# Two-hop graph network on one core: statistics of x made per loaded piece, the nodes' own terms kept in SBUF, edge arrays loaded later

## The chip, the core and the metric

The kernel runs on one core of a Trainium2 chip. The metric is the device time of one execution in microseconds (us). The engines are named as the profile names them: PE (TensorE), DVE (VectorE), ACT (ScalarE), POOL (GpSimd), SP (SyncE, which here only issues DMAs). Each engine works its instructions off in the order in which they stand, and waits on semaphores.

## What is computed

There are 12,500 nodes with 128 features and 212,500 edges sorted by target. A typed message pass is followed by a two-hop, degree-normalised propagation; both have a layer norm and a relu ahead of them.

```python
h = maximum(layernorm(x), 0)
m = where(edge_type == 0, h[src] @ W_data.T + b_data, h[src] @ W_control.T + b_control)
x = x + relu(segment_sum(m, dst) + (h @ W_self.T + b_self))     # the last bracket: the nodes' own terms
h = maximum(layernorm(x), 0)
d = rsqrt(degree); y = h; out = h
for _ in range(2):
    y = segment_sum(y[src] * (d[src] * d[dst])[:, None], dst)
    out = out + y
return x + out / 3
```

## The kernel before

Nodes lie in 98 blocks of 128. **The opening** loads x into SBUF (`x_all`, lines 511 to 520) in five pieces (`LOADS`) of 20 blocks, the last of 18, then the three edge arrays (lines 522 to 524). DVE makes the layer norm's statistics: one `bn_stats` per block as each piece lands (lines 1065 to 1068), and, when all five are measured, one chain of six small instructions over all 98 columns (`variances`, lines 1074 to 1082), a square root on ACT (line 773), and a reciprocal and a product on DVE (lines 1086 and 1087) that give each row's scale and bias.

**The pair loop** then works off 49 pairs of blocks. For pair i, ACT makes h with two activations (`make_h`, line 777), PE transposes it (`turn_h`, line 861), ACT copies the transpose to SBUF (`copy_h`, line 791), PE multiplies it with three weights (`type_h`, line 869: two message types and the own term, 384 columns a block), DVE adds the biases out of PSUM (`add_biases`, line 1095), and SP stores the two types to `typed_table` (line 530) and the own term to `own_rows` (line 532) in DRAM. The written order on ACT is: h of pair i+1, copy of pair i. On PE it is: transpose of pair i+1, products of pair i. So both are one pair ahead, and the products of two pairs fit in PSUM. POOL meanwhile casts the edge arrays to float and combines source and type (lines 692 to 703); from pair `EDGE_STEP` on, PE, DVE and SP also transpose and store the edges' indices.

**The gathers.** When all pairs are stored and the indices made (lines 713 to 715), POOL fetches message rows with one indirect DMA for each 128 edges (`gather`, line 709), eight in a group, four groups in a ring. PE sums a group by target with a one-hot matrix (line 904), DVE adds it up. There are 208 groups in the first pass and 107 in each of two hops. In the first pass, each 512 finished nodes are a batch: DVE's `finish` (line 1216) adds the own term, which SP has loaded back from `own_rows` into `own_in` (line 566), and normalises; beside that, dense 0/1 "strips" are built from cells of edge pairs, which POOL fetches per batch (`gather_cells`, line 748). In the hops PE also multiplies the strips with a table (line 1012).

Of the kernel before, what the change touches and what calls it, by code (L numbers as in the profile page):

```python
# [5 lines left out]
P = 128  # L6
# [5 lines left out]
NODE_BLOCKS = 4  # L12
# [3 lines left out]
MESSAGES = 4  # L16
KINDS = 3
LOADS = 5
EDGE_STEP = 24
# [16 lines left out]
CELL_END = 206  # L36
XIN = 3
# [28 lines left out]
def gnn_kernel(nc, x, src, dst, edge_type, w_data, b_data, w_control, b_control, w_self, b_self, out):  # L66
# [125 lines left out]
    with ExitStack() as ctx:  # L192
# [31 lines left out]

        x_all = region(real_blocks * P, start=0)
# [10 lines left out]
        below, above = src_f[:, 0:groups], src_f[:, groups:2 * groups]  # L236

        quad_hot = [region(QUAD * real_blocks * CELL // 2, BF16, start=0).rearrange("p (w n) -> p w n", w=QUAD)]
# [3 lines left out]
        cell_low = region(DENSE_TILES * CELLS)  # L242
        cell_key = region(DENSE_TILES * CELLS)
# [40 lines left out]
        cell_first = sbuf("cell_first", [2, 1], I32)  # L284
# [16 lines left out]
        messages = [flat[:, 4 * PAIR_NODES + n * PAIR * KINDS * P:4 * PAIR_NODES + (n + 1) * PAIR * KINDS * P]  # L301
# [40 lines left out]
        message_ready = semaphore("message_ready")  # L342
        message_stored = semaphores("message_stored", MESSAGES)

# [120 lines left out]
        TURN, PLACE, FETCH, CELLS_TURN = 2, 4, 10, 12  # L465
# [4 lines left out]
        assert all(event_slot(s) + CELLS_TURN + 1 <= slot_of_quad(s * NODE_BLOCKS * QUADS) for s in range(DENSE_BATCHES))  # L470

        def small_reads(slot, kind):

            now = (slot, (TURN, PLACE, CELLS_TURN).index(kind))
            return [sum((event_slot(s) + later, n) < now for s in range(total if later == TURN else DENSE_BATCHES))
                    for n, later in enumerate((TURN, PLACE, CELLS_TURN))]
# [8 lines left out]
        def edge_round(i):  # L485

            n = i - (EDGE_STEP + 2)
            return n if 0 <= n < 2 * rounds else None

# [7 lines left out]
        def _(sp):  # L497
# [23 lines left out]
            sp.wait_ge(padded_edges, 3)  # L521
            edges(raw_src, src, src_in)
            edges(raw_type, edge_type, type_in)
            edges(raw_dst, dst, dst_in)

            both_types = typed_table.rearrange("(b p k) f -> p b (k f)", p=P, k=2)
            by_block = own_rows.rearrange("(b p) f -> p b f", p=P)
            for i in range(pairs):
                sp.wait_ge(message_ready, i + 1)
                sp.dma_start(both_types[:, i * PAIR:(i + 1) * PAIR, :], messages[i % MESSAGES][:, :, 0:2 * P]  # L530
                             ).then_inc(message_stored[i % MESSAGES], 16)
                sp.dma_start(by_block[:, i * PAIR:(i + 1) * PAIR, :], messages[i % MESSAGES][:, :, 2 * P:3 * P]
                             ).then_inc(message_stored[i % MESSAGES], 16)
# [15 lines left out]
            def load_nodes(n, k, s, before):  # L549
# [6 lines left out]
                if k == 0:  # L556
# [3 lines left out]
                    if s == total - 1:  # L560
                        sp.dma_start(xin[0:tail, place, (whole - first) * P:(whole - first + 1) * P], x[whole * P:n_nodes, :]
                                     ).then_inc(xin_in[place], 16)
                    if n >= 2:
# [36 lines left out]
            with sp.If(flag > 0):  # L600
                for k in range(HOPS + 1):
                    for s in range(total):
                        load_nodes(k * total + s, k, s, (k - 1) * total + s)
# [3 lines left out]
            with sp.Else():  # L607
# [21 lines left out]
                def load_event(k, n, s):  # L629
                    load_nodes(n, k, s, event_of[k - 1][s] if k else None)  # L630
# [34 lines left out]
        def _(pool):  # L665
# [47 lines left out]
            for i in range(MESSAGES):  # L713
                pool.wait_ge(message_stored[i], 32 * count_of(pairs, MESSAGES, i))
# [24 lines left out]
            with pool.Else():  # L739
# [3 lines left out]
                def gather_cells(s):  # L743
                    pool.wait_ge(pairs_stored, 16)
                    pool.wait_ge(cells_placed, s + 1)
                    if s >= 2:
# [3 lines left out]
                        in_offset=bass.IndirectOffsetOnAxis(ap=cell_first[:, s % 2, :], axis=0)).then_inc(cells_in[s % 2], 16)  # L750
# [15 lines left out]
        def _(act):  # L766
# [5 lines left out]
            act.wait_ge(variance_ready, 1)  # L772
            act.activation(spread, spread, ACT.Sqrt).then_inc(spread_ready, 1)
# [676 lines left out]
```

## Time and profile before

| | before |
|---|---|
| median of 3 runs | 4424.83 us (4423.72 to 4427.59) |
| the profiled execution, device time | 4424.5 us |
| span of the profiled execution | 4422.7 us |
| busy in the span | PE 78%, POOL 73%, DVE 41%, ACT 18% |
| opening, pair loop | 0 to about 36.7 us, to about 121 us |
| POOL's gathers | 123.68 us to the end |

Busy shares are of the span. A row of the timeline gives start, duration, engine, line, operation, output and inputs, a count where equal instructions in a row are merged, and in brackets how long the engine had been idle and what released it. "PEclk" is the clock granted to TensorE as a share of 2.4 GHz. A line marked SPq is SP's issue of a DMA, not its transfer.

### The profile page before, as it was taken

The numbers are of one execution on the slowest core, as the hardware profiler recorded it, in microseconds if no ns is written. First come the engines' busy times: TensorE is split into PE (matmuls) and PEld (weight loads), VectorE is DVE, ScalarE is ACT, GpSimd is POOL, SyncE is SP. The second block draws the span as 40 slices with busy tenths as digits, with TensorE's granted clock in tenths as the row PEclk, the third lists the DMA queues.
The fourth block names the chain that finished last, engine by engine and source line by source line (L and its number), as shares of the span: only waits on it lengthen the run. The fifth ranks groups of instructions, "written<-read, shape, count | busy, mean of one in ns | idle before, by whom it ended". The sixth has DMA issues, their size and how long they took to land.

```text
span 4422.7 us, 53716 instructions
## 1 busy us (share of the span) xinstructions
PE 3438.3 (78%) x20277; PEld 2342.9 (53%) x20277; DVE 1818.2 (41%) x3080; ACT 783.3 (18%) x1908; POOL 3249.8 (73%) x3452
## 2 busy tenths in 40 slices
PE   6446676676666666666659999999976999999996
PEld 4344444444444444444436666666654666666665
DVE  6314666666676667667621222122121111111111
ACT  4002333333343333333310000000000000000000
POOL 2677777777777777777767777777776777777776
PEclk9555666666666676666669999999987999999997
DMA  7323454444444444444476766767657666666663
GB/s 231 89 66 95 140 179 147 142 158 154 154 166 151 146 137 161 153 153 166 155 262 226 249 234 230 240 229 236 230 159 268 228 230 224 214 225 216 212 225 95
DMA packets 349931, 815.68 MB, mean 184 GB/s; under 512 B 64454, under 2 KB 261585, under 8 KB 318947
## 3 DMA queue, kind: packets, MB, share of 16 engines
q1 hardware_dynamic: 240483, 589.33, 37.4%
q0 software_dynamic: 108320, 222.45, 17.6%
q8 instruction: 164, 2.69, 0.2%
q14 instruction: 100, 0.82, 0.1%
q10 hardware_dynamic: 864, 0.39, 0.0%
HBM read 585.17 MB, written 226.75 MB: 184 GB/s over the span
## 4 chain that ended last, share of the span: by engine, by line
POOL 64%; issue 21%; PE 10%; DMA 3%; SPq 1%; DVE 1%; ACT 0%; POOLq 0%; DVEq 0%
POOL rows L709 64%; PE wide L1012 5%; PE sums_bank L904 2%; PE wide L869 1%; DMA rows<-typed_table,index 1%; SPq L617 1%; DMA big<-parts 1%; DMA rows<-hop_table,index 1%; DVE big L1062 0%; SPq L626 0%; DMA big<-in_x 0%; POOL big L748 0%; PE turned_bank L861 0%; PE sums_bank L861 0%; PE sums_bank L912 0%
## 5 line engine op out<-in xcount | busy, mean ns | idle before, releaser
L709 POOL DMA_INDIRECT rows<-hop_table,index x1706 | 1624.6, 952 | 553.1 <-issue 517.5
L709 POOL DMA_INDIRECT rows<-typed_table,index x1661 | 1589.3, 957 | 581.1 <-issue 504.0
L904 PE MATMUL sums_bank<-hot,rows 128*128 128x80 f32 x6734 | 1089.7, 331 | 705.5 <-DMA rows<-typed_table,index 533.3
L1012 PE MATMUL wide<-big 128*128 128x384 bf16 x9408 | 1586.9, 329 | 26.2 <-DMA big<-parts 26.2
L904 PEld LDWEIGHTS sums_bank<-hot,rows 128*128 128x128 f32 x6734 | 1055.9, 245 | 769.5 <-issue 737.1
L1012 PEld LDWEIGHTS wide<-big 128*128 128x128 bf16 x9408 | 929.9, 100 | 627.2 <-DMA big<-parts 30.7
L1322 DVE TENSOR_TENSOR sums<-sums_bank,sums 128x80 f32 x422 | 100.9, 239 | 1864.3 <-PE sums_bank L904 1312.2
L833 ACT CAST big<-wide 128x392 bf16<-128x392 f32 x1536 | 621.0, 513 | 1153.4 <-PE wide L975 1153.3
L975 PE MATMUL wide<-big 128*128 128x392 bf16 x1536 | 539.7, 440 | 182.7 <-DVE big L1358 145.0
L1358 DVE TENSOR_TENSOR big<-count_up,big 128x1568 bf16<-128x1568 f32 x384 | 681.1, 1774 | 0.0
L975 PEld LDWEIGHTS wide<-big 128*128 128x128 bf16 x1536 | 144.2, 107 | 545.2 <-ACT big L833 271.3
L1307 DVE TENSOR_TENSOR hot<-count_up,local 128x640 f32<-128x640 f32 x422 | 340.9, 808 | 0.3
L1355 DVE TENSOR_TENSOR big<-count_up,big 128x512 bf16<-128x512 f32 x384 | 259.7, 676 | 84.5 <-PE wide L975 83.4
L811 ACT CAST split<-scaled 128x512 bf16<-128x512 f32 (+1 forms) x50 | 30.5, 610 | 1055.5 <-DVE scaled L1243 1055.5
L1386 DVE TENSOR_REDUCE own_in<-wide 128x128 f32<-128x384 f32 x96 | 53.5, 557 | 320.4 <-PE wide L1012 320.3
L912 PE MATMUL sums_bank<-hot,one_short 128*1 128x80 bf16 x1661 | 129.5, 243 | 0.0
L912 PEld LDWEIGHTS sums_bank<-hot,one_short 128*1 128x1 bf16 x1661 | 89.7, 103 | 26.1
L869 PE MATMUL wide<-w_all,rows 128*128 128x384 f32 x196 | 73.5, 500 | 0.0
L1095 DVE TENSOR_TENSOR rows<-wide,b_all 128x768 f32<-128x768 f32 x49 | 46.9, 957 | 30.8 <-PE wide L869 30.8
L1243 DVE TENSOR_TENSOR scaled<-fresh,inv 128x512 f32<-128x512 f32 (+1 forms) x50 | 34.1, 683 | 36.8 <-ACT fresh L777 34.6
L803 ACT ACTIVATE batch_spread<-batch_spread 128x8 f32<-128x8 f32 x25 | 6.2, 249 | 240.1 <-DVE batch_spread L1082 240.1
L1254 DVE TENSOR_TENSOR split<-left,split 128x512 bf16<-128x512 f32 (+1 forms) x50 | 34.1, 681 | 33.8 <-ACT split L813 33.8
(138 smaller groups left out, 877.5 us busy)
## 6 DMA issues: line engine op xcount, KB each, us to landing
big<-strips SPq DMA_DIRECT2D x192, 1568.0 KB
strips<-big SPq DMA_DIRECT2D x48, 3136.0 KB
rows<-hop_table,index POOLq DMA_INDIRECT x1706
rows<-typed_table,index POOLq DMA_INDIRECT x1661
parts<-split SPq DMA_DIRECT2D x50, 384.0 KB, 6.1
big<-parts SPq DMA_DIRECT2D x14, 1344.0 KB, 14.4
hop_table<-scaled SPq DMA_DIRECT2D x50, 256.0 KB, 8.2
resid<-xin SPq DMA_DIRECT2D x50, 256.0 KB, 8.5
```

What stands on the lines that cost most here:

```text
L709: pool.indirect_dma_start(out=rows[:, o % RING, c, :], out_offset=None, in_=tables[k], in_offset=bass.IndirectOffsetOnAxis(ap=index[:, chu ...
L833: act.copy(strip_ring[tile % 2][:, :, w * CELL:(w + 1) * CELL], wide[:, nth % CELL_BANKS, 0:real_blocks * CELL].rearrange("p (b n) -> p b ...
L869: last = pe.matmul(wide[:, i % 2 * PAIR + b, 0:KINDS * P], normed_t[i % 2][:, b * P:(b + 1) * P], w_all[:, :], start=True, stop=True)
L904: last = pe.matmul(sums_bank[:, bank, 0:columns], rows[:, slot, c, :], hots[:, c, :], start=(c == 0), stop=(c == size - 1))
L912: last = pe.matmul(sums_bank[0:1, bank, P:P + columns], one_short[:, 0:1], upper, start=(c == 0), stop=(c == size - 1))
L975: pe.matmul(wide[:, nth % CELL_BANKS, 0:real_blocks * CELL], quad_low[quad % 2][:, w, :], quad_hot[quad % 2][:, w, :], start=True, stop=Tr ...
L1012: last = pe.matmul(wide[:, nth % 4, 0:SPLITS * P], strip_ring[tile % 2][:, b, :], table_parts[:, b, :], start=(b == 0), stop=(b == real_bl ...
L1307: dve.tensor_tensor(hot[:, slot, :, :], counting(CHUNKS, WINDOW), local[:, group * CHUNKS:(group + 1) * CHUNKS].unsqueeze(2).to_broadcast( ...
L1322: last = dve.tensor_tensor(into, sums_bank[:, o % 2, 0:WINDOW], into, ALU.add)
L1355: dve.tensor_tensor(quad_low[place], counting(QUAD, P), cell_low[:, cells].unsqueeze(2).to_broadcast([P, QUAD, P]), ALU.is_equal)
L1358: dve.tensor_tensor(quad_hot[place], counting(QUAD, columns), cell_key[:, cells].unsqueeze(2).to_broadcast([P, QUAD, columns]), ALU.is_equ ...
L1386: dve.tensor_reduce(own_in[:, q % 2, b * P:(b + 1) * P], wide[:, nth % 4, 0:SPLITS * P].rearrange("p (n f) -> p f n", n=SPLITS), AX_X, ALU.add
```

## The change

- **Pieces.** `measure_load(n)` does the `bn_stats` and the six-instruction chain for one piece; `root(n)` is that piece's square root on ACT; `scale_load(n)` the reciprocal and the product. Piece 0 is done ahead of the pair loop. Piece n (1 to 4) is measured in the loop, behind the bias addition of pair 10n - 6 (4, 14, 24, 34), its root stands on ACT behind the copy of the same pair, and its scales are made behind the bias addition of the next pair.
- **Own terms.** The bias addition is two instructions: the two types go to `messages` (now six buffers, not four), the own term goes into `x_all`, in place of that pair's x. `own_rows` is no longer stored, and `finish` reads the own term from `x_all` (a branch for uneven inputs, not taken here, still stores and loads it).
- **Edges** are loaded behind the stores of pairs 3, 6 and 9, and their later steps begin at pair 30, not 24.
- **Cells** are fetched just ahead of the strips that need them, into room for 3 batches, since `x_all` now stays occupied through the first pass.

```diff
-MESSAGES = 4
+MESSAGES = 6
-EDGE_STEP = 24
+EDGE_STEP = 30
+MEASURE_AHEAD = 6
+EDGE_LOADS = (3, 6, 9)
...
+        fetch_slot = [max(event_slot(s) + FETCH, first_quad_slot(s) - CELLS_AHEAD) for s in range(DENSE_BATCHES)]
+        cells_turn_slot = [slot + CELLS_TURN for slot in fetch_slot]
...
+        def measured_behind(i):
+
+            n = (i + MEASURE_AHEAD) * PAIR // load
+            return n if n < LOADS and (i + MEASURE_AHEAD) * PAIR % load == 0 else None
...
-                sp.dma_start(by_block[:, i * PAIR:(i + 1) * PAIR, :], messages[i % MESSAGES][:, :, 2 * P:3 * P]
-                             ).then_inc(message_stored[i % MESSAGES], 16)
+                if i == EDGE_LOADS[0]:
+                    sp.wait_ge(padded_edges, 3)
+                    edges(raw_src, src, src_in)
...
-                        if event_slot(s) + FETCH == o:
+                        if fetch_slot[s] == o:
                             gather_cells(s)
...
-            act.wait_ge(variance_ready, 1)
-            act.activation(spread, spread, ACT.Sqrt).then_inc(spread_ready, 1)
+            def root(n):
+                blocks = blocks_of_load(n)
+                act.wait_ge(variance_ready, n + 1)
+                act.activation(spread[:, blocks], spread[:, blocks], ACT.Sqrt).then_inc(spread_ready, 1)
...
+            root(0)
             act.wait_ge(norm_ready, 1)
             make_h(0)
             for i in range(pairs):
                 if i + 1 < pairs:
+                    if load_of_pair(i + 1) > load_of_pair(i):
+                        act.wait_ge(norm_ready, load_of_pair(i + 1) + 1)
                     make_h(i + 1)
                 copy_h(i)
+                if measured_behind(i):
+                    root(measured_behind(i))
...
-                    pe.wait_ge(message_ready, i - 1)
+                    pe.wait_ge(own_ready, i - 1)
...
+                made = wide[:, i % 2 * PAIR:(i % 2 + 1) * PAIR, 0:KINDS * P]
+                dve.tensor_tensor(messages[i % MESSAGES], made[:, :, 0:2 * P], biases[:, :, 0:2 * P], ALU.add).then_inc(message_ready, 1)
+                dve.tensor_tensor(in_blocks(x_all[:, i * PAIR_NODES:(i + 1) * PAIR_NODES], PAIR), made[:, :, 2 * P:3 * P],
+                                  biases[:, :, 2 * P:3 * P], ALU.add).then_inc(own_ready, 1)
...
+            measure_load(0)
+            scale_load(0)
+            dve.wait_ge(weights_turned, 1)
+            dve.tensor_copy(w_all[:, :], turned[:, 0:KINDS * P]).then_inc(weights_copied, 1)
             for i in range(pairs):
                 add_biases(i)
+                if measured_behind(i):
+                    measure_load(measured_behind(i))
+                if i and measured_behind(i - 1):
+                    scale_load(measured_behind(i - 1))
...
-                    dve.wait_ge(own_rows_in[n % 2], 16 * (n // 2 + 1))
-                    dve.tensor_tensor(fresh[:, 0:columns], source, own_in[:, n % 2, 0:columns], ALU.add).then_inc(fresh_made, 1)
+                    if own is None:
+                        dve.wait_ge(own_rows_in[n % 2], 16 * (n // 2 + 1))
+                        own = own_in[:, n % 2, 0:columns]
+                    dve.tensor_tensor(fresh[:, 0:columns], source, own, ALU.add).then_inc(fresh_made, 1)
```

How the instructions stand is shown for two engines, before and after in turn. Line numbers of the changed kernel are its own: its L1108 is `bn_stats` (before L1062), L1112 to L1119 the chain of variances (L1075 to L1082), L1131 and L1132 reciprocal and product, L1142 and L1143 the two halves of the bias addition (L1095), L815 the square root, L819 `make_h`, L833 `copy_h`.

DVE before, from the last piece's landing to the first bias additions:

```order
L1062 BN_STATS big<-big 128x6 [waits x_in4]
L1062 BN_STATS big<-big 128x6 x17
L1071 COPY w_all<-turned_bank 128x384 [waits weights_turned]
L1075 TENSOR_TENSOR big<-big 128x98 [waits x_measured]
L1076 TENSOR_TENSOR big<-big 128x98
L1077 TENSOR_TENSOR big<-big 128x98
L1078 SCALAR_TENSOR_TENSOR big<-big 128x98 [waits step]
L1080 SCALAR_TENSOR_TENSOR big<-big 128x98 [waits step]
L1082 TENSOR_SCALAR big<-big 128x98 [waits step]
L1086 RECIPROCAL big<-big 128x98 [waits spread_ready]
L1087 SCALAR_TENSOR_TENSOR big<-big 128x98 [waits step]
L1095 TENSOR_TENSOR rows<-wide,b_all 128x768 [waits typed_summed] x4
```

DVE after, from the own term of pair 4 to the messages of pair 5 in the pair loop:

```order
L1143 TENSOR_TENSOR big<-wide,b_all 128x256
L1108 BN_STATS big<-big 128x6 [waits x_in1]
L1108 BN_STATS big<-big 128x6 x19
L1112 TENSOR_TENSOR big<-big 128x20 [waits x_measured]
L1113 TENSOR_TENSOR big<-big 128x20
L1114 TENSOR_TENSOR big<-big 128x20
L1115 SCALAR_TENSOR_TENSOR big<-big 128x20 [waits step]
L1117 SCALAR_TENSOR_TENSOR big<-big 128x20 [waits step]
L1119 TENSOR_SCALAR big<-big 128x20 [waits step]
L1142 TENSOR_TENSOR rows<-wide,b_all 128x512 [waits typed_summed]
```

The chain that stood once ahead of the loop now stands, for a fifth of the columns each time, between two pairs' bias additions.

ACT before, around the copy of pair 4 (a copy, then the two activations of h of pair 6, then the copy of pair 5):

```order
L791 COPY rows<-turned_bank 128x256 [waits h_turned,typed_summed]
L777 ACTIVATE rows<-big 128x128 [waits h_turned]
L777 ACTIVATE rows<-big 128x128
L791 COPY rows<-sums_bank 128x256 [waits h_turned,typed_summed]
L777 ACTIVATE rows<-big 128x128 [waits h_turned]
```

ACT after, at the same place:

```order
L833 COPY rows<-turned_bank 128x256 [waits h_turned,typed_summed]
L815 ACTIVATE big<-big 128x20 [waits variance_ready]
L819 ACTIVATE rows<-big 128x128 [waits h_turned]
L819 ACTIVATE rows<-big 128x128
L833 COPY rows<-sums_bank 128x256 [waits h_turned,typed_summed]
```

The square root of the next piece now stands between the copy of pair 4 and h of pair 6, and waits for DVE's chain.

## Rows read from the trace of the kernel before

**Rows 1.** The page's costliest groups: count, busy us, mean ns, idle before.

```profile
L709 POOL DMA_INDIRECT rows<-hop_table,index x1706 | 1624.6, 952 | 553.1 <-issue 517.5
L709 POOL DMA_INDIRECT rows<-typed_table,index x1661 | 1589.3, 957 | 581.1 <-issue 504.0
```

**Rows 2.** POOL's waits, whole span: us in total, times, longest us.

```profile
POOL rows L709 <- DMA own_rows<-rows: 75.2, 1, 75.2
POOL rows L709 <- DMA hop_table<-scaled: 33.8, 2, 22.6
POOL rows L709 <- PE sums_bank L912: 1.8, 6, 0.3
```

**Rows 3.** Timeline, end of the pair loop and POOL's first gather.

```profile
119.82 0.96 DVE L1095 TENSOR_TENSOR rows<-wide,b_all 128x768 f32<-128x768 f32 x1 [0.33 <-PE wide L869]
...
121.21 0.49 SPq L532 DMA_DIRECT2D own_rows<-rows  x1
...
123.68 1.46 POOL L709 DMA_INDIRECT rows<-typed_table,index  x1 [75.19 <-DMA own_rows<-rows]
```

**Rows 4.** Timeline of the opening: statistics, variances, square root, first h.

```profile
9.65 3.96 DVE L1062 BATCH_NORM_STATS2 big<-big 128x6 f32<-128x128 f32 x20 [7.02 <-DMA big<-in_x]
...
31.57 0.32 DVE L1075 TENSOR_TENSOR big<-big 128x98 f32<-128x98 f32 x1
...
32.39 1.52 DVE L1078 SCALAR_TENSOR_TENSOR big<-big 128x98 f32<-128x98 f32 x1
...
34.49 0.28 ACT L773 ACTIVATE big<-big 128x98 f32<-128x98 f32 x1 [29.08 <-DVE big L1082]
...
36.66 1.65 ACT L777 ACTIVATE rows<-big 128x128 f32<-128x128 f32 x4 [1.89 <-DVE big L1087]
```

**Rows 5.** Timeline of the pair loop: its first products, and one steady pair.

```profile
38.84 2.89 PE L869 MATMUL wide<-w_all,rows 128*128 128x384 f32 x4
...
41.95 2.34 PE L869 MATMUL wide<-w_all,rows 128*128 128x384 f32 x4
...
44.35 1.13 PE L869 MATMUL wide<-w_all,rows 128*128 128x384 f32 x3
...
45.86 1.46 PE L869 MATMUL wide<-w_all,rows 128*128 128x384 f32 x4
...
46.39 0.88 ACT L777 ACTIVATE rows<-big 128x128 f32<-128x128 f32 x2
...
47.16 0.38 PE L861 MATMUL sums_bank<-identity,rows 128*128 128x128 f32 x2
...
47.36 0.96 DVE L1095 TENSOR_TENSOR rows<-wide,b_all 128x768 f32<-128x768 f32 x1 [0.55 <-PE wide L869]
```

**Rows 6.** Timeline, one batch's `finish`: the same chain over 4 columns.

```profile
522.54 0.17 DVE L1075 TENSOR_TENSOR batch_means<-batch_bn 128x4 f32<-128x4 f32 x1
...
523.28 0.39 DVE L1082 TENSOR_SCALAR batch_spread<-batch_squares 128x4 f32<-128x4 f32 x1
...
526.71 1.65 ACT L777 ACTIVATE fresh<-xin,batch_shift,batch_rstd 128x128 f32<-128x128 f32 x4 [0.49 <-DVE batch_shift L1227]
```

**Rows 7.** Timeline of PE in a hop, before and after an idle stretch.

```profile
2840.07 8.13 PE L1012 MATMUL wide<-big 128*128 128x384 bf16 x49
...
3118.93 3.47 PE L904 MATMUL sums_bank<-hot,rows 128*128 128x80 f32 x16 [4.62 <-DMA rows<-hop_table,index]
3122.19 9.99 PE L1012 MATMUL wide<-big 128*128 128x384 bf16 x49
3132.02 1.91 PE L904 MATMUL sums_bank<-hot,rows 128*128 128x80 f32 x16
```

**Rows 8.** Table by stretch: busy PE, PEld, DVE, ACT, POOL; PEclk; DMA share; GB/s.

```profile
3118.00:3124.00 6.00, 5.07 (x22) 4.20 (x23) 0.97 (x2) 0.00 (x0) 4.48 (x6) 0.60 0.19 53
```

**Rows 9.** Timeline of POOL on the edge arrays.

```profile
36.49 4.42 POOL L699 TENSOR_SCALAR big<-big 128x1664 f32<-128x1664 f32 x1
...
40.99 3.71 POOL L701 TENSOR_TENSOR big<-big 128x1664 f32<-128x1664 f32 x1
```

More of the change, by code:

```diff
@@ L36 @@
 CELL_END = 206
+CELL_BATCHES = 3
 XIN = 3
@@ L236, in gnn_kernel @@
         below, above = src_f[:, 0:groups], src_f[:, groups:2 * groups]
-        quad_hot = [region(QUAD * real_blocks * CELL // 2, BF16, start=0).rearrange("p (w n) -> p w n", w=QUAD)]
+        steps_up = src_f[:, 2 * groups:2 * groups + pair_chunks]
+        inside = type_f
+        rises = pair_tile.rearrange("p c n -> p (c n)")[:, 0:pair_chunks]
+        assert 2 * groups + pair_chunks <= chunks
+        quad_hot = [region(QUAD * real_blocks * CELL // 2, BF16, start=real_blocks * P).rearrange("p (w n) -> p w n", w=QUAD)]
         quad_hot += [region(QUAD * real_blocks * CELL // 2, BF16).rearrange("p (w n) -> p w n", w=QUAD)]
         quad_low = [region(QUAD * P // 2, BF16).rearrange("p (w n) -> p w n", w=QUAD) for _ in range(2)]
-        cell_low = region(DENSE_TILES * CELLS)
-        cell_key = region(DENSE_TILES * CELLS)
+        cell_low = region(CELL_BATCHES * P)
+        cell_key = region(CELL_BATCHES * P)
         cell_rows = [region(2 * P).rearrange("p (e n) -> p e n", n=2) for _ in range(2)]
@@ L547, in _, with load_nodes @@
                          pair_tile.rearrange("p (k e) n -> p k (e n)", k=PAIR_TILES)).then_inc(pairs_stored, 16)
-            def load_nodes(n, k, s, before):
+            def load_nodes(n, k, s, before, own):
                 place = n % XIN
@@ L562, in load_nodes @@
                                      ).then_inc(xin_in[place], 16)
+                    if not own:
+                        return
                     if n >= 2:
@@ L1063, in measure @@
                 return last
-            for n in range(LOADS):
-                dve.wait_ge(x_in[n], 16 * (1 + (n == LOADS - 1)))
-                first, end = n * load, min((n + 1) * load, real_blocks)
-                measure(bn[:, first:end, :], x_all[:, first * P:end * P], end - first).then_inc(x_measured, 1)
-            dve.wait_ge(weights_turned, 1)
-            dve.tensor_copy(w_all[:, :], turned[:, 0:KINDS * P]).then_inc(weights_copied, 1)
-            dve.wait_ge(x_measured, LOADS)
             def variances(statistics, mean, difference, square, into, ready, wait):
@@ L1082, in variances, with measure_load, scale_load @@
                 dve.tensor_scalar(into, square, EPS, None, ALU.add).then_inc(ready, 1)
-            variances(bn, means, skew, squares, spread, variance_ready, done)
-            dve.wait_ge(spread_ready, 1)
-            done(dve.reciprocal(rstd, spread))
-            dve.scalar_tensor_tensor(out=shift, in0=means, scalar=-0.5, in1=rstd, op0=ALU.mult, op1=ALU.mult).then_inc(norm_ready, 1)
+            def measure_load(n):
+                blocks = blocks_of_load(n)
+                dve.wait_ge(x_in[n], 16 * (1 + (n == LOADS - 1)))
+                measure(bn[:, blocks, :], x_all[:, blocks.start * P:blocks.stop * P], blocks.stop - blocks.start).then_inc(x_measured, 1)
+                dve.wait_ge(x_measured, n + 1)
+                variances(bn[:, blocks, :], means[:, blocks], skew[:, blocks], squares[:, blocks], spread[:, blocks], variance_ready, done)
+            def scale_load(n):
+                blocks = blocks_of_load(n)
+                dve.wait_ge(spread_ready, n + 1)
+                done(dve.reciprocal(rstd[:, blocks], spread[:, blocks]))
+                dve.scalar_tensor_tensor(out=shift[:, blocks], in0=means[:, blocks], scalar=-0.5, in1=rstd[:, blocks],
+                                         op0=ALU.mult, op1=ALU.mult).then_inc(norm_ready, 1)
             biases = b_all[:, :].unsqueeze(1).to_broadcast([P, PAIR, KINDS * P])
@@ L1187, in take_degrees, with finish @@
                 dve.tensor_scalar(spread_now[:, 1, :], degree, 1.0, None, ALU.max).then_inc(degree_read, 1)
-            def finish(n, k, s, source, turn, splits):
+            def finish(n, k, s, source, turn, splits, own=None):
                 blocks = held(s)
@@ L1416, in _ @@
                             if k == 0:
-                                take_degrees(s, min(s, DENSE_BATCHES))
+                                take_degrees(s, sum(place_slot[b] < i for b in range(DENSE_BATCHES)))
                             if is_dense(k, s):
```

94 lines of the change are left out of this document (53 added, 41 removed).

## The prediction

> **What bounds the kernel now.** I read the costliest groups first, then what POOL waits for, then the timeline of the opening. POOL's gathers are 3367 instructions of about 0.95 us, each followed by a gap of about 0.3 us that waits for nothing the profile shows [rows 1]; (1624.6 + 1589.3 + 553.1 + 581.1) is 4348 us with every wait in it. Between its first gather at 123.68 us [rows 3] and the end, POOL really stops for 33.8 us alone, at the two changes from one table to the next; PE is named as releaser a few times, for no more than the usual 0.3 us [rows 2]. So from 123.68 us on the time is POOL's, and the one large wait in it is the first: 75.2 us for the last store of the pair loop [rows 2]. **The question is when POOL's first gather starts; a shift of it goes one to one into the end.** What the change does to the first pass (no loads of own terms, less DMA traffic, later cell fetches) is worth nothing unless POOL starts to wait there.
>
> **What the opening looks like.** The first piece is there at 9.65 us and its 20 statistics take 3.96 us. The chain over all columns starts only at 31.57 us, and the first h at 36.66 us [rows 4]. The loop then runs at PE's pace: from 44.35 to 45.86 us one pair takes 1.51 us, while DVE works 0.96 us of it and is idle 0.55 us [rows 5].
>
> **The start of the loop, gained.** After the change the chain needs piece 0 alone. Its statistics end at 9.65 + 3.96 = 13.6 us. The chain over 98 columns took 34.49 - 31.57 = 2.9 us, of which one product took 1.52 us [rows 4]; over 4 columns it took 523.67 - 522.54 = 1.1 us [rows 6]. 20 columns are near the small one: 1.1 us. The root is 0.3 us; reciprocal and product took 1.89 us for 98 columns [rows 4], 0.49 us for 4 [rows 6]; I take 0.6 us. With 0.1 us between engines, h starts at 15.7 us, not 36.66: **-21.0 us** (by the 98-column times -18).
>
> **The pieces inside the loop, paid.** DVE's order shows the chain between the bias additions of pairs 4 and 5, and ACT's order the root between the copy of pair 4 and h of pair 6. ACT works in order, so while the root waits for DVE, h of pair 6 and the copy of pair 5 wait behind it; PE has pair 4's products left to do and then nothing, since both its next transpose and its next products need ACT. DVE in turn measures only behind the bias addition of pair 4, so nothing of it overlaps PE. Counted from the end of pair 4's products: bias addition 1.0 us (0.96 us in one piece [rows 5]; in two pieces a little more), 20 statistics 4.0 us, chain 1.1 us, root 0.3 us, two activations of h 0.88 us [rows 5], five hand-overs of about 0.05 us: 7.5 us until PE's next transpose. In the steady loop that transpose starts 0.16 us before the products end (47.16 against 45.86 + 1.46 us [rows 5]). So PE stands 7.65 us for each of pieces 1 to 3, and 7.25 us for piece 4 with its 18 blocks: 30.2 us. At pair 34 PE can turn some edge tiles meanwhile, about 0.5 us. **+29.7 us.** The name "ahead" promises that the scales are ready well before they are used, and they are, four pairs early; the price is not in the scales but in the engine that waits for them in line.
>
> **PE slow after each stop, paid.** At the loop's start, after long idling, the first two pairs take 5.51 us to the third (44.35 - 38.84) where steady ones take 3.02 us: 2.5 us lost [rows 5]. In a hop, after 4.62 us without work, 16 matmuls took 3.47 us and the next 49 took 9.99 us, against 1.91 and 8.13 us on either side: 3.4 us lost [rows 7], with a mean granted clock of 0.60 there [rows 8], so partly the lower level of 1.2 GHz. A stop of 7.6 us is longer than that one, so each of four is priced at the loop's own 2.5 us (bounds 0 and 3.4): **+10 us** (0 to 13.6).
>
> **The edge work, moved beside the chains.** Before, POOL's casts ran beside bias additions, which have one input in PSUM; those took 0.96 us all along. One product of the chain, with both inputs in SBUF, took 1.52 us beside a POOL cast, where its successors took a quarter of a microsecond: about 1.3 us of waiting [rows 4]. After the change the last array is issued behind pair 9, by my times at 47 us; as before, some 6 us later its cast starts, and POOL is then busy until about 67 us, with instructions of 4.42, 3.71 and again 3.7 us [rows 9]. Piece 2's chain starts at 58 us, inside that. If its first instruction waits for the one then running, that is 1 us; if its instructions take turns with POOL's, up to 9 us, the rest of POOL's work. I take **+4 us** (0 to 9), nearer the single wait that the trace shows.
> The Trainium skill ("SBUF — State Buffer", Who interferes with whom) says that a VectorE instruction with two SBUF inputs and a GpSimd instruction that reads SBUF exclude each other for a whole instruction, the earlier one winning. The 1.52 us row agrees; by that rule the 1 to 9 us would be whole POOL instructions, so nearer the upper end, and the sum some 5 us more.
>
> **What ends the loop.** The last store was the own term's, issued at 121.21 us behind the types' [rows 3]. It goes, and the types are ready 0.3 us sooner, since their addition is a third shorter: **-0.8 us**. Steady pairs stay at 1.51 us: DVE's two additions of about 1.0 us fit, and PE's two pairs of room cover them; if they took over 1.5 us, each pair would cost the excess. The edges' turning keeps its cost, six pairs later, and their data lands tens of us ahead of it. Six message buffers cover stores that queue behind x.
>
> **The first pass.** SP gives up 49 stores and 25 loads. DVE's addition in `finish` has the same shape from another buffer. The 12 cell fetches stand elsewhere in POOL's order, each one gather's length as before; the semaphores they wait for are set many groups earlier. POOL does not wait for PE there now [rows 2], so faster landing gains nothing: 0 us. The cover is thin in the places where PE is named with 0.3 us; if a moved cell turn delays PE in one of them, a few us are lost; if nothing does, none can be gained. I keep 3 us either way out of the sum.
>
> **Sum.** -21.0 + 29.7 + 10 + 4 - 0.8 = +21.9 us, on the profiled execution's 4424.5 us (its span and 1.8 us around it; the median is 0.3 us above): **4446 us**. With no clock loss and no port wait it is 4432 us; with the upper bounds 4455 us.
>
> **Rivals.**
> *Hidden* (faster): statistics and chains disappear in DVE's idle 0.55 us a pair, and the earlier start is kept whole: 4424.5 - 21.8 = 4403 us. For it: the profile's DVE is idle a third of the loop, and 49 pairs of 0.55 us are 27 us of room. Against it: the chain stands in one lump of 6 us, and ACT's root in line behind it. It decides if ACT's h of pair 6 runs before the root.
> The Trainium skill ("Perfetto Trace Analysis", Optimization Strategy) says that interleaving stages with different most-contended engines can improve a kernel. By it this case would be the likely one; no row of the trace before bears it out, since it shows no interleaved chain.
> *Only DVE holds* (no change): ACT gets past the root and PE does pairs 5 and 6 out of its room; it then stands for 7.5 - 3.0 us or so, 4.2 us with the next addition, 17 us in all. With about half the clock loss and the port wait: 4424.5 - 21.8 + 17 + 5 + 4 = 4429 us. It needs another order on ACT than the one shown.
> *Clock holds*: the stops are there, but the pairs behind them run at 1.51 us: 4436 us. For it: PEclk is no record of single matmuls, and no stop of this length inside this loop exists before. Against it: the loop's first pairs and the hop's row.
> *Worse*: POOL's casts hold more than one piece's chain, or the first pass makes POOL wait: 4456 to 4465 us.
>
> **How the numbers follow.** Forecast 0.70, clock holds 0.12, only DVE holds 0.05, hidden 0.08, worse 0.05. Faster or slower means by over 0.2%, 8.8 us, about what a measurement of this kernel can tell from no change: under 4416 or over 4433.7 us. The forecast's own cases lie at 4438 to 4455 us, all slower; the clock's at 4432 to 4437, mostly slower; so slower 0.84, same 0.07, faster 0.09. The range leaves out the hidden case and the worse one: 4430 to 4456 us.
>
> **What would show it.** Right: the first h near 15.7 us; four stretches of 7 to 8 us (more at piece 2) in which PE is idle, each ended by ACT's h, and ACT's square root at the head of its waits with some 6 us each; the two pairs behind each stop near 3 us; POOL's first gather near 145 us, and from there on the same 4301 us to the end. Wrong: a loop of unbroken pairs; PE idle for under 5 us a piece; POOL's first gather under 124 us; or a new wait of POOL behind the first gather.

## The result and the profile after

| | before | after |
|---|---|---|
| median | 4424.3 us (8 runs) | 4440.7 us (8 runs, 4438.42 to 4443.41) |
| profiled execution, span | 4422.7 us | 4437.9 us |
| POOL's first gather | 123.68 us | 139.84 us |
| from there to the end of the span | 4299.0 us | 4298.1 us |

The change makes the kernel slower: the ratio is 1.0037 (1.0026 to 1.0048), +16.4 us where +21.9 was predicted. The time lies inside the predicted range, below its middle.

The first thing to read is the page's costliest groups, which answer [rows 1]:

```profile
L749 POOL DMA_INDIRECT rows<-hop_table,index x1706 | 1622.4, 951 | 553.2 <-issue 518.7 <-DMA hop_table<-scaled 33.9 <-PE sums_bank L951 0.6
L749 POOL DMA_INDIRECT rows<-typed_table,index x1661 | 1591.0, 958 | 580.8 <-issue 504.3 <-DMA typed_table<-rows 74.9 <-PE sums_bank L959 1.5
```

Counts are those of before, means and gaps differ by at most 1 ns and 0.3 us, and there is no new wait. So behind the first gather nothing has changed, and the whole difference (16.16 us) stands ahead of it. The timeline there, answering [rows 3], shows that the types' store is now the last thing that POOL waits for:

```profile
136.73 0.69 DVE L1142 TENSOR_TENSOR rows<-wide,b_all 128x512 f32<-128x512 f32 x1 [0.27 <-PE wide L916]
...
139.84 1.56 POOL L749 DMA_INDIRECT rows<-typed_table,index  x1 [74.93 <-DMA typed_table<-rows]
```

At the other end of that stretch, the timeline of the opening answers [rows 4]:

```profile
9.61 3.96 DVE L1108 BATCH_NORM_STATS2 big<-big 128x6 f32<-128x128 f32 x20 [6.99 <-DMA big<-in_x]
...
14.48 0.18 DVE L1119 TENSOR_SCALAR big<-big 128x20 f32<-128x20 f32 x1
...
15.47 1.65 ACT L819 ACTIVATE rows<-big 128x128 f32<-128x128 f32 x4 [0.56 <-DVE big L1132]
```

The first h starts at 15.47 us, 21.19 us sooner than before. So the pair loop starts 21 us sooner, and POOL's first gather comes 16 us later: between the two lie 37 us more. The waits of the first 300 us (total, times, longest) say where:

```profile
ACT big L815 <- DVE big L1119: 43.2, 5, 9.4
...
PE turned_bank L908 <- ACT rows L819: 31.5, 5, 7.2
```

ACT's square root (L815) waits five times for the chain's last instruction (L1119), and PE waits five times for ACT's h (L819); one of the five on each is the loop's start. The timeline around the first of the other four shows the whole hand-over:

```profile
25.37 1.46 PE L916 MATMUL wide<-w_all,rows 128*128 128x384 f32 x4
33.91 0.69 PE L908 MATMUL turned_bank<-identity,rows 128*128 128x128 f32 x2 [7.08 <-ACT rows L819]
34.39 2.77 PE L916 MATMUL wide<-w_all,rows 128*128 128x384 f32 x4
36.95 0.64 PE L908 MATMUL sums_bank<-identity,rows 128*128 128x128 f32 x2
...
38.98 0.38 PE L908 MATMUL turned_bank<-identity,rows 128*128 128x128 f32 x2
```

```profile
27.80 3.95 DVE L1108 BATCH_NORM_STATS2 big<-big 128x6 f32<-128x128 f32 x20
31.79 0.19 DVE L1112 TENSOR_TENSOR big<-big 128x20 f32<-128x20 f32 x1
...
32.65 0.18 DVE L1119 TENSOR_SCALAR big<-big 128x20 f32<-128x20 f32 x1
```

```profile
32.86 0.22 ACT L815 ACTIVATE big<-big 128x20 f32<-128x20 f32 x1 [8.37 <-DVE big L1119]
32.99 0.86 ACT L819 ACTIVATE rows<-big 128x128 f32<-128x128 f32 x2
```

Read it from PE's first line down: the products of pair 4 end at 26.83; DVE does that pair's additions, then 20 statistics and the chain until 32.8; ACT's root has waited 8.37 us, and h of pair 6, which needs nothing of this piece, is only made behind it; PE goes on at 33.91. The next pairs are slow as well: the transposes follow each other in 8.75, 3.04 and 2.03 us, where steady ones take 1.51. The table of stretches (columns as in [rows 8]) shows a steady one first, then the 3 us behind each stop:

```profile
22.30:25.30 3.00, 3.00 (x14) 1.84 (x13) 2.05 (x4) 1.52 (x4) 0.00 (x0) 1.00 0.94 333
33.90:37.00 3.10, 3.10 (x7) 1.78 (x8) 0.00 (x0) 2.02 (x6) 0.46 (x1) 0.50 0.00 0
...
58.40:61.50 3.10, 3.05 (x7) 1.73 (x8) 0.00 (x0) 2.07 (x6) 3.02 (x2) 0.50 0.00 0
83.70:86.80 3.10, 3.04 (x6) 1.73 (x7) 0.00 (x0) 2.08 (x7) 0.00 (x0) 0.50 0.00 0
111.20:114.60 3.40, 3.32 (x8) 2.00 (x9) 0.00 (x0) 2.10 (x7) 0.00 (x0) 0.50 0.00 0
```

After each of the four stops the granted clock is 0.50, the lower of TensorE's two levels, and the next transpose comes 3.04 to 3.25 us later, about twice the steady 1.51. Piece 2 also met POOL's edge work:

```profile
52.92 4.42 POOL L739 TENSOR_SCALAR big<-big 128x1664 f32<-128x1664 f32 x1
57.42 3.70 POOL L741 TENSOR_TENSOR big<-big 128x1664 f32<-128x1664 f32 x1
61.20 3.71 POOL L743 TENSOR_TENSOR big<-big 128x1664 f32<-128x1664 f32 x1
```

```profile
56.26 0.19 DVE L1112 TENSOR_TENSOR big<-big 128x20 f32<-128x20 f32 x1
...
57.12 0.25 DVE L1119 TENSOR_SCALAR big<-big 128x20 f32<-128x20 f32 x1
...
63.05 1.90 DVE L1132 SCALAR_TENSOR_TENSOR big<-big 128x20 f32<-128x20 f32 x1
```

The chain (56.26 to 57.37) ran unhindered, just ahead of POOL's next instruction. Only the scales' product (L1132) was caught: 1.90 us instead of 0.18, until 64.95, where POOL's instruction ends at 64.91. One pair there took 2.68 us instead of 1.51.

### The profile page after: what moved, and what is told of

It reads as the page before. It is cut to its first block, busy times and chain, and to the rows that moved or that the text cites. A ratio compares the mean times of both kernels' runs of the same rounds, so it can differ in the third digit from the quotient of the medians.

```text
span 4437.9 us, 53737 instructions
## 1 busy us (share of the span) xinstructions
PE 3455.9 (78%) x20277; PEld 2354.1 (53%) x20277; DVE 1824.9 (41%) x3161; ACT 783.3 (18%) x1912; POOL 3248.5 (73%) x3452
## 4 chain that ended last, share of the span: by engine, by line
POOL 66%; issue 21%; PE 9%; DMA 2%; DVE 1%; SPq 1%; ACT 0%; POOLq 0%; DVEq 0%; ACTq 0%
POOL rows L749 66%; PE wide L1059 5%; PE sums_bank L951 2%; PE wide L916 2%; DMA rows<-typed_table,index 1%; SPq L657 1%; DVE big L1108 0%; DMA big<-parts 0%; DMA rows<-hop_table,index 0%; SPq L666 0%; POOL big L788 0%; DMA big<-in_x 0%; PE turned_bank L908 0%; PE sums_bank L908 0%; ACT rows L819 0%
## 5 line engine op out<-in xcount | busy, mean ns | idle before, releaser
L1142 DVE TENSOR_TENSOR rows<-wide,b_all 128x512 f32<-128x512 f32 x49 | 33.8, 691 | 42.8 <-PE wide L916 42.8
```

## The experiments

Ten experiments ran, the last three of them repeats, in three groups, each group on one chip beside the kernel before (medians there: 4423.97, 4424.01 and 4426.63 us). Ratios are to that kernel. Each edit is to the changed kernel unless said otherwise.

**Root and scales three pairs later** (first group). ACT no longer meets the root while DVE is still measuring.

```diff
-                if measured_behind(i):
-                    root(measured_behind(i))
+                if i >= 3 and measured_behind(i - 3):
+                    root(measured_behind(i - 3))
...
-                if i and measured_behind(i - 1):
-                    scale_load(measured_behind(i - 1))
+                if i >= 3 and measured_behind(i - 3):
+                    scale_load(measured_behind(i - 3))
```

> The changed kernel with ACT's square root of a piece three pairs later (behind the copy of pair 7, 17, 27, 37) and DVE's scales behind the bias addition of that pair; what DVE does between two bias additions stays the same. Theory of the prediction (ACT waits in line for DVE's chain, so a stop holds 7.2 us): PE now has two more pairs to do while DVE measures, 3.0 us of each stop are gone, stops of about 4.2 us, 12 us in all: about 4429 us, if the slow pairs behind a stop stay. Rival (DVE's lump alone holds PE, ACT's order does not matter): stops of 7.2 us as in the changed kernel, 4441 us. Rival for the clock: with stops of 4 us the pairs behind them run at full speed, another 9 us less, about 4420 us.

Measured 4435.5 us, 1.0024 (1.0015 to 1.0033); the first gather is at 131.21 us. No stop is ended by ACT's h any more. In this kernel's timeline the stop at piece 2 is ended by DVE's addition:

```profile
54.13 2.90 PE L916 MATMUL wide<-w_all,rows 128*128 128x384 f32 x4 [3.90 <-DVE big L1143]
...
61.73 0.69 PE L908 MATMUL turned_bank<-identity,rows 128*128 128x128 f32 x2 [2.87 <-DVE big L1143]
```

```profile
58.37 2.38 DVE L1132 SCALAR_TENSOR_TENSOR big<-big 128x20 f32<-128x20 f32 x1
```

PE's stop is 3.8 to 3.9 us at pieces 1 to 3, not 7.1 to 7.2. So about half of each stop came from the root's place in ACT's order, and the other half is DVE's lump, which holds the bias additions that free PSUM. The stops shrank as the theory said, and the clock still drops behind one of 3.9 us (2.90 us for four products), as it had also reckoned. What the theory lacked is POOL: the scales' product, now elsewhere, waited 2.2 us for it (58.37) and held PE for another 2.87 us, with slow pairs behind that stop too. By the distances between transposes, beside those of the changed kernel, pieces 1, 3 and 4 gave back 3.3, 3.5 and 2.5 us, while piece 2 lost 1.6. (A further 1.0 us of the earlier gather is x landing sooner in that execution: its first transpose starts at 15.47 us, not 16.49.) "ACT's order" is a cause, but half of one.

**PE kept busy in the stop** (first group). PE runs 16 products that nobody reads in each of the first three stops.

```diff
                 type_h(i)
+                if measured_behind(i) and measured_behind(i) < LOADS - 1:
+                    for _ in range(16):
+                        pe.matmul(edge_bank[:, 0:2 * P], identity[:, :], w_all[:, 0:2 * P], start=True, stop=True)
```

> The changed kernel with 16 products of 128 columns by 256 without a reader on PE, written to an idle PSUM bank, right behind the products of pairs 4, 14 and 24: PE works through about 6.9 us of the first three stops. Theory (the slow pairs behind a stop are PE's clock falling while PE idles): the pairs behind these stops run at 1.5 us at once, 2.05 + 1.7 + 2.7 us = 6.5 us less, about 4434 us. Rival (they are slow because ACT, DVE and PE have to fill their pipeline again): no change, 4441 us.

Measured 4438.4 us, 1.0032 (1.002 to 1.0044), profiled at a first gather of 133.85 us: 6.0 us sooner than in the changed kernel, 1.2 of them because x landed sooner in that execution. The timeline of PE at piece 1, where the 16 products are 32 matmuls:

```profile
25.86 7.07 PE L939 MATMUL sums_bank<-w_all,identity 128*128 128x256 f32 x32
33.10 0.44 PE L908 MATMUL turned_bank<-identity,rows 128*128 128x128 f32 x2 [0.17 <-ACT rows L819]
...
34.75 0.38 PE L908 MATMUL sums_bank<-identity,rows 128*128 128x128 f32 x2
...
36.27 0.38 PE L908 MATMUL turned_bank<-identity,rows 128*128 128x128 f32 x2
```

The wait for h is as long as before (8.75 us from transpose to transpose), but the pairs behind it take 1.65 and 1.52 us: 0.15 us lost instead of 2.05. At pieces 2 and 3 it is the same (1.65 and 1.64 us for the first pair), while the fourth stop, left empty, still has 3.25 us. The table of stretches, behind the first and the fourth stop, has the clock:

```profile
33.10:36.10 3.00, 3.00 (x12) 1.95 (x13) 1.15 (x3) 2.90 (x9) 0.81 (x1) 1.00 0.00 0
106.00:109.00 3.00, 3.00 (x6) 1.72 (x7) 0.00 (x0) 2.02 (x6) 0.00 (x0) 0.50 0.00 0
```

ACT, DVE and PE start anew behind all four stops, but the pairs are slow only where PE had idled and the granted clock is 0.50; refilling the engines' line costs at most the 0.15 us. Of the 6.1 us so gained at the three pieces, 1.6 went again at piece 2, where the loop now stood differently to POOL's work (one pair of 4.27 us, where it was 2.68).

**Statistics spread over the loop** (first group). Piece 1 is measured ahead of the loop; of pieces 2 to 4, DVE does two or three blocks behind each bias addition, the chain in two halves and the scales in pairs of their own; ACT's root stands later as well.

```diff
+BLOCKS_AT = {}
+for first, counts in ((40, [(i, 2) for i in range(1, 11)]), (60, [(i, 2) for i in range(13, 23)]),
+                      (80, [(25, 3), (26, 3)] + [(i, 2) for i in range(27, 33)])):
...
+HALF_AT = {11: 2, 23: 3, 33: 4}
+REST_AT = {12: 2, 24: 3, 34: 4}
+ROOT_AT = {4: 1, 15: 2, 26: 3, 36: 4}
...
                 add_biases(i)
-                if measured_behind(i):
-                    measure_load(measured_behind(i))
+                if i in BLOCKS_AT:
+                    measure_blocks(*BLOCKS_AT[i])
+                if i in HALF_AT:
+                    half_variances(HALF_AT[i])
...
```

> The changed kernel with piece 1 measured ahead of the loop, while PE works on the first pair, and pieces 2 to 4 spread over the pairs: two (at two pairs three) statistics behind each bias addition, the chain in two halves behind two pairs, the square root on ACT and the scales some pairs later, when they no longer wait. Theory (the loss is the lump and ACT's place in line, not DVE's work as such): no stops, the start of the loop is kept whole, -21 - 0.8 - 0.8 us on the kernel before and 2 to 4 us for additions pushed late, about 4405 us. Rival (DVE has no room for this work at all: 1.10 us of additions and 0.39 us of statistics in 1.51 us): DVE becomes the bound of the loop, 0.2 us or more a pair, over 4412 us.

Measured 4407.8 us, 0.9961 (0.9947 to 0.9975): faster than before by 16 us, with the work of pieces 2 to 4 in the loop and that of piece 1 beside PE's first pair. It is 3 us above the expectation; two pairs ahead of the edge tiles still took 2.30 and 3.50 us, the longer one where DVE's product waited for POOL (last section). PE and DVE in the loop, and POOL's first gather:

```profile
29.66 1.46 PE L925 MATMUL wide<-w_all,rows 128*128 128x384 f32 x4
...
31.17 1.46 PE L925 MATMUL wide<-w_all,rows 128*128 128x384 f32 x4
```

```profile
31.23 0.69 DVE L1173 TENSOR_TENSOR rows<-wide,b_all 128x512 f32<-128x512 f32 x1
31.84 0.41 DVE L1174 TENSOR_TENSOR big<-wide,b_all 128x256 f32<-128x256 f32 x1
32.17 0.48 DVE L1117 BATCH_NORM_STATS2 big<-big 128x6 f32<-128x128 f32 x2
32.74 0.69 DVE L1173 TENSOR_TENSOR rows<-wide,b_all 128x512 f32<-128x512 f32 x1
```

```profile
107.29 1.55 POOL L758 DMA_INDIRECT rows<-typed_table,index  x1 [49.21 <-DMA typed_table<-rows]
```

Two statistics take 0.48 us, and DVE's period stays at PE's 1.51 us. So DVE's idle share of the loop was real room; what the changed kernel lacks is not time on DVE but the cutting of the work into pieces that fit into it, with nobody waiting in line for them. This run changes both at once; the late root alone is the first experiment.

**Statistics made twice** (second group): the 20 statistics of pieces 1 to 4 are repeated, all else as it is.

```diff
+                if n:
+                    done(measure(bn[:, blocks, :], x_all[:, blocks.start * P:blocks.stop * P], blocks.stop - blocks.start))
                 measure(bn[:, blocks, :], x_all[:, blocks.start * P:blocks.stop * P], blocks.stop - blocks.start).then_inc(x_measured, 1)
```

> The changed kernel with the statistics of pieces 1 to 4 made twice (the second time behind the first), so that DVE's lump is longer by 20 (18) instructions of 0.194 us and a hand-over: 4.0 us for three pieces, 3.6 us for the last. Theory (nothing of the lump overlaps PE, and POOL's first gather shifts with it one to one): stops of about 11.2 us, first gather 15.6 us later than in the changed kernel, near 155 us, time about 4456 us, with the same loss in the pairs behind a stop. Rival (part of the lump lies in PE's or POOL's slack): less than 10 us more, under 4451 us.

Measured 4462.4 us, 1.0085 (1.0071 to 1.0099): more than expected. PE's four stops are 11.07, 15.40, 11.14 and 9.89 us, against 7.08, 7.22, 7.14 and 6.28. The first of them:

```profile
39.87 0.69 PE L908 MATMUL turned_bank<-identity,rows 128*128 128x128 f32 x2 [11.07 <-ACT rows L819]
```

Three have grown by just the 3.6 to 4.0 us of work put in, so a stop is paid one to one. The second grew by 8.2 us, and DVE's timeline says why:

```profile
66.28 1.07 DVE L1112 TENSOR_TENSOR big<-big 128x20 f32<-128x20 f32 x1
...
67.59 3.56 DVE L1115 SCALAR_TENSOR_TENSOR big<-big 128x20 f32<-128x20 f32 x1
```

Moved by a few us, the chain fell into POOL's two TENSOR_TENSOR (63.60 to 67.30 and 67.37 to 71.10 us there) and waited for the end of each: 0.9 and 3.4 us. In this profiled execution x also landed 1.3 us later than in that of the changed kernel, and the gathers took 6 us longer, so the single span says less than the stops.

**Edges sooner** (second group, one run): the last edge array is loaded behind pair 7, so that POOL's work lies on piece 2's chain.

```diff
-EDGE_LOADS = (3, 6, 9)
+EDGE_LOADS = (3, 6, 7)
```

> The changed kernel with the third edge array loaded behind pair 7 instead of 9, some 3 us sooner, so that piece 2's chain on DVE falls into POOL's first addition of two arrays (3.7 us) and no longer into the end of its comparison (4.4 us). Theory (a DVE instruction with two SBUF inputs and POOL's instruction exclude each other; in the changed kernel the chain started 3.3 us behind the start of the comparison and just missed it): the chain's first instruction waits for the rest of POOL's addition, 2 to 3.5 us, and maybe another 3.7 us behind the next one; the stop at piece 2 grows by as much. Rival (POOL's arithmetic does not hold DVE's chain, as the changed kernel's profile seems to say): chain of 1.1 us, stop as before. The whole time, one look, moves by less than can be told.

One time of 4445.7 us, with the first gather at 143.97 us. POOL and DVE at piece 2, and PE's stop:

```profile
56.06 3.69 POOL L741 TENSOR_TENSOR big<-big 128x1664 f32<-128x1664 f32 x1
59.82 3.73 POOL L743 TENSOR_TENSOR big<-big 128x1664 f32<-128x1664 f32 x1
```

```profile
56.50 3.29 DVE L1112 TENSOR_TENSOR big<-big 128x20 f32<-128x20 f32 x1
...
60.03 3.55 DVE L1115 SCALAR_TENSOR_TENSOR big<-big 128x20 f32<-128x20 f32 x1
```

```profile
65.09 0.69 PE L908 MATMUL turned_bank<-identity,rows 128*128 128x128 f32 x2 [13.62 <-ACT rows L819]
```

Two of the six instructions wait for a whole POOL instruction each: L1112 ends at 59.79, POOL's first at 59.75; L1115 at 63.58, POOL's second at 63.55. The stop is 13.62 us instead of 7.22. This is the upper half of the range of the prediction's port term, and it takes little to get there: POOL's first TENSOR_TENSOR starts 0.44 us before the chain here, and 1.16 us behind its start in the changed kernel. The first gather moved by 4.1 us only, because the scales' product no longer waits and the pairs behind the third and fourth stop lose 1.5 us less. One whole time is too little for a ratio; the rows carry this point.

**Own terms and cells alone** (second group): all statistics and one chain ahead of the loop, edges early, as before the change.

```diff
-            measure_load(0)
-            scale_load(0)
+            for n in range(LOADS):
+                blocks = blocks_of_load(n)
+                dve.wait_ge(x_in[n], 16 * (1 + (n == LOADS - 1)))
+                measure(bn[:, blocks, :], x_all[:, blocks.start * P:blocks.stop * P], blocks.stop - blocks.start).then_inc(x_measured, 1)
...
+            variances(bn, means, skew, squares, spread, variance_ready, done)
...
-EDGE_STEP = 30
+EDGE_STEP = 24
```

> The changed kernel with all statistics and one chain ahead of the loop and the edges loaded behind x, as in the kernel before; the own terms in SBUF without a store, six message buffers, the cells' later fetch and the first pass are the changed kernel's. Theory (these parts move only the last store of the loop): first gather 0.8 us sooner than in the kernel before, 122.9 us, time 4423 us, no difference that the measurement shows. Rival (fewer stores and loads relieve the DMA queues and POOL's gathers run faster, or the moved cells make POOL wait): 5 us or more to either side.

Measured 4424.8 us, 1.0002 (0.9993 to 1.0011), with the first gather at 122.29 us. Saved stores and loads, the halved bias addition and the later cell fetches are worth nothing measurable, that is at most 5 us by the interval; the 16 us belong to the statistics in the loop and the edges loaded later, which this kernel takes back together.

**Spread, with edges and turning later** (second group): the spread kernel with its second edge array loaded behind pair 5, its third behind pair 11, and edge steps from pair 36.

```diff
-EDGE_LOADS = (3, 6, 9)
-EDGE_STEP = 30
+EDGE_LOADS = (3, 5, 11)
+EDGE_STEP = 36
```

> The spread version with the edge arrays loaded behind pairs 3, 5 and 11 and the edges' later steps from pair 36 on, so that POOL's casts miss piece 2's chain and scales, and the turning of edges no longer shares its pairs with statistics. Theory: the 0.8 us and 2.0 us that DVE waited for POOL there and about 2 us of the crowded pairs go: first gather near 103 us, about 4403 us. Rival (POOL's work then meets piece 3's chain instead): no gain, 4408 us.

Measured 4406.2 us, 0.9961 (0.9947 to 0.9974), the same as the spread kernel within the intervals; the profiled first gather is 3 us sooner (104.24 us). The expected 4403 us did not come, nor did its rival's 4408. Its median is the lowest here, but neither it nor either of the two edits is shown to gain anything over the spread kernel.

**The three again, on one chip** (third group): the changed kernel itself, the late root and the busy PE, unedited.

> The changed kernel itself, run beside the next two on one chip, so that they are compared with it and not only with the kernel before: 4440 to 4441 us, first gather near 140 us.

> The kernel with the late square root once more, beside the changed kernel: its first gather came 8.6 us sooner than in the changed kernel's profile, but its time was only 5 us shorter. Theory (the rest from the first gather on is the same and differs from run to run): 7 to 9 us below the changed kernel of this job. Rival (something of the earlier start is given back in the hops): 5 us or less.

> The kernel that keeps PE at work in the first three stops once more, beside the changed kernel: its first gather came 6.0 us sooner than in the changed kernel's profile, its time was 2.4 us shorter. Theory: 5 to 7 us below the changed kernel of this job. Rival (given back later): 3 us or less.

Measured 4444.0, 4434.2 and 4439.2 us: ratios 1.0041 (1.0027 to 1.0054), 1.0018 (1.0009 to 1.0027) and 1.003 (1.0019 to 1.0041); first gathers at 141.66, 131.44 and 136.10 us. The changed kernel came 3 us above what was expected, on a chip where the kernel before is 2 us slower as well. Side by side, the late root gives back 9.9 us and the busy PE 4.9 us of the 17.4 us that the change costs there: the first slightly more than its theory said (7 to 9 us), the second slightly less (5 to 7). The runs of the late root (up to 4437.3 us) and of the changed kernel (from 4441.4) lie apart; those of the busy PE (up to 4441.8) just meet the changed kernel's, so the clock's share rests more on the distances between transposes than on the medians.

## Why the prediction was right

The forecast held, in its direction, its place and nearly all of its terms.

- **The question.** That a shift of POOL's first gather goes one to one into the end held: 16.16 us there, 15.2 us at the end of the span.
- **The start.** Predicted -21.0, measured -21.19 us. The chain over 20 columns took 1.05 us, as the four-column one of [rows 6] suggested.
- **The stops.** Predicted +29.7 us in four stops of 7.65 and 7.25 us. Transposes stand 8.75, 8.90, 8.82 and 8.42 us apart; beyond the steady 1.51 (1.97 for the last, which has edge tiles in its period) that is 7.24 + 7.39 + 7.31 + 6.45 = 28.4 us. The first three are 0.3 to 0.4 us smaller than said, and so is the fourth, for which the prediction had 6.75 us after taking off the edge tiles. ACT's root waited 8.4 to 8.5 us in each, where some 6 us were said: ACT had come to it 2.3 us before PE's products ended (24.49 and 26.83 us at piece 1). The experiment with the root later confirms the mechanism in ACT's order, and the doubled statistics confirm the price per us.
- **The clock.** Predicted +10 us from the loop's own first pairs. Measured beyond steady pairs: 2.05, 1.73, 2.72 and, beside the edges' tiles, 2.27, together 8.8 us; with PE kept busy 0.15 us at the first of them. Only the first pair behind a stop is near 3 us; the second took 1.71 to 2.92, the last figure beside edge tiles. The "clock holds" rival falls.
- **POOL beside the chain.** This is the mis-sized term: predicted +4 us (0 to 9), measured +1.2 us, and at the scales' product, not at the chain. Piece 2's chain began at 56.26 us, not at 58, and POOL's next TENSOR_TENSOR only at 57.42: the chain was through 0.05 us before it. The mechanism was right (the waits end with POOL's instructions), but by about 1 us it fell elsewhere. With the edges loaded two pairs sooner the stop grew by 6.4 us. So that this term stayed near nothing is luck of the timing, which the prediction could not read to 1 us.
The Trainium skill ("SBUF — State Buffer", Who interferes with whom) says that a VectorE instruction with two SBUF inputs and a GpSimd instruction that reads SBUF exclude each other for a whole instruction, the earlier one winning. The TENSOR_TENSOR rows agree to 0.05 us; for POOL's TENSOR_SCALAR they do not quite (last section). The 5 us more that the prediction worked out by that rule did not come, because the chain met none of POOL's TENSOR_TENSOR; in the kernel with the edges sooner it met two, and the stop shows them.
- **The last store.** Predicted -0.8 us; from the last addition to the first gather it took 3.86 us before and 3.11 after, -0.75.
- **The first pass.** Predicted 0 us, and the kernel with own terms and cells alone shows it, within its interval.

A gain that the prediction did not name is the loop's own first pairs: the types of the third pair start 4.70 us after those of the first (17.65 to 22.35), where it was 5.51 [rows 5], -0.8 us. The sum of what was measured is -21.2 + 28.4 + 8.8 + 1.2 - 0.8 - 0.8 = +15.6 us, against 16.16 us at the first gather. The other 0.6 us lies in the nine pairs with edge tiles: between their transposes they take 18.23 us before and 27.54 us after, 9.31 us more, of which the fourth stop and its clock loss are 8.72. The span's last 0.9 us lies behind the first gather; the gathers' own time was 0.5 us less in that execution. Of the 5.5 us by which the medians fell short of the forecast, the port term is 2.8, and stops and clock are 2.5 together.

Of the rivals, "hidden" (4403 us) describes the spread kernel, not this one: it came to 4406 to 4408 us once the lumps were cut up. The rival named a rule of the Trainium skill ("Perfetto Trace Analysis", Optimization Strategy), that interleaving stages with different most-contended engines can help. The runs here show both: it costs 16 us with lumps of 6 us, and gains 16 us with pieces of about half a microsecond and the root later. "Only DVE holds" describes the late root; it said 4429 us, and 4434 to 4436 came, since the pairs behind the shorter stops are slow as well, and POOL made a second stop at piece 2.

What stays open: from the first gather to the end the profiled executions differ by up to 6 us (4298.1 to 4304.1; the changed kernel itself gave 4298.1 and, again, 4303.1), mostly in the time of the gathers themselves (3213.4 and 3218.5 us busy in these two). It isn't tied to any edit here, and no run explains it.

## What to carry to other kernels

Work that is moved into a pipelined loop should come in pieces smaller than the idle time of its engine in one round: here 0.48 us fitted and 6 us did not. A mean idle share says how much fits, not how much at once. An instruction that waits for such work holds everything behind it on its own engine, so put it some rounds later, where what it waits for is long done. And where the bounding engine is TensorE, look whether a stop costs more than its length: behind each of the four here another 1.7 to 2.7 us were lost at the lower clock.

## What the runs showed of the hardware

POOL's TENSOR_SCALAR (one SBUF tensor read, 128x1664, 4.42 us by its record) seems to exclude DVE for only some 3.3 us of it. In the spread kernel, its product waited beside that instruction, which starts at 46.05 us and is recorded until 50.47:

```profile
46.05 4.42 POOL L748 TENSOR_SCALAR big<-big 128x1664 f32<-128x1664 f32 x1
```

```profile
47.23 2.18 DVE L1163 SCALAR_TENSOR_TENSOR big<-big 128x20 f32<-128x20 f32 x1
```

It ended at 49.41, 3.36 us after POOL's start. In the changed kernel, piece 2's chain started 3.34 us after the start of the same instruction and was not held at all; in the late root's repeat it started 3.15 us behind, and its first instruction took 0.24 us instead of 0.19. Beside TENSOR_TENSOR the waits end within 0.05 us of the recorded end, and in the kernel before, beside CAST, some 0.1 us behind it. Whether the record is too long or the exclusion ends early, these runs don't tell.

The clock fell behind short stops as it did behind those of 7 us: four products took 2.77 us behind the stop of 7.08 us, 2.19 to 2.90 us behind those of 3.83 to 4.35 us and 2.77 us behind one of 2.87 us in the kernel with the root later, against 1.46 us in steady pairs, and 1.46 to 1.54 us where PE had work that nobody reads. At a stop of 2.5 us it went either way. In the two executions of the kernel with PE kept busy, behind the wait for POOL at piece 2, the first kept its clock (1.00) and the second fell to 0.50 within the four products:

```profile
63.31 1.53 PE L916 MATMUL wide<-w_all,rows 128*128 128x384 f32 x4 [2.52 <-DVE big L1146]
```

```profile
63.67 2.16 PE L916 MATMUL wide<-w_all,rows 128*128 128x384 f32 x4 [2.51 <-DVE big L1146]
```
